# Node scores from the projected rows instead of folded weights, with one-hots built in pieces and unsplit maxima: a graph-attention and expert kernel on one core

## Chip, core and metric

One core of a Trainium2 chip runs the whole program. The metric is the device time in microseconds (us), the median of several executions. The engines are TensorE (PE), VectorE (DVE), ScalarE (ACT), GpSimd (POOL) and SyncE (SP); ScalarE's, GpSimd's and SP's queues also issue DMAs.

## The reference

```
x (1250, 512); src, dst (20000,), sorted by dst
# graph attention on _layernorm(x), 8 heads h of 64 columns
Wx    = x @ Ws[h] + Wb[h]
s     = leaky_relu(Wx[dst] @ a_w[h, :64] + Wx[src] @ a_w[h, 64:] + a_b[h], 0.2)
alpha = softmax of s over the edges with the same dst
out_h = segment_sum(alpha[:, None] * Wx[src], dst)
x     = x + concat(out_h)
# then on _layernorm(x): layernorm with gain and bias, q/k/v,
# l2-normed q and k, causal attention with 8 heads, Wo,
# 8 experts (512 -> 256 -> 512, gelu), mixed by a softmax gate
x     = x + that
```

All is float32. Products of full accuracy are made of three TensorE products of split operands: a high part (rounded), a low part (the rest), high*high + high*low + low*high.

## The kernel before, in words

The 1250 nodes are padded to ten tiles of 128 rows (`NT` = 10). The program is a row of blocks. All engines meet between two blocks.

`project_nodes` (the opening stage) norms each tile on VectorE (`norm`), transposes it on TensorE, splits it (high part on ScalarE, low part on VectorE), and multiplies it by `W` into `psW` and by `Wa` into `psS`. `Wa` is the weight matrix folded with the attention vectors: for every row of W and every head the product with `a_row`, summed over the head's 64 columns (L447 to L453; half of the products are GpSimd's, L336); `score_bias` is the same of `Wb`. `results` (L422) adds the biases and leaves a row of 512 values and 8 source scores in `row`, which SP stores to `source_table`, two tiles in flight. `flag_windows` (L245) checks the ranges of the targets. At the end the scores of all nodes are bounded (L477, L478), reduced over the partitions on GpSimd (L344), written as bfloat16 terms into the window table, and GpSimd issues the first eight gathers (`G_ahead`).

`find_maxima` does nothing for these inputs. `sum_edges` (the edge stage) works on 13 units: 12 groups of 13 tiles of 128 edges and a tail of 32 edges, which comes second. For each tile GpSimd issues an indirect DMA (`gather_tile`, L155) of the 128 source rows; buffers are reused after three units. VectorE builds one-hots of a unit (`early`: L844 the transposed one in bfloat16, L846 the other in float32), adds up the logits, and multiplies the rows by the exponentials (L875). TensorE adds the rows up by target. SP loads the unit's `window_rows` and `targets_row`, fetches and stores the sums; before that it loads six small vectors (L789, L793).

`project_heads` makes q, k and v. `attend` runs over eight heads and three chunks of query tiles. TensorE makes the scores first only for their maxima, which VectorE takes from PSUM (L1459). The maxima of a chunk are split into a high and a low part (L1464, L1465), transposed on TensorE (L1519) and put as extra rows into `QM` (L1445), so that the second scores come out with the maximum subtracted. `combine_heads` and `run_experts` follow; the change doesn't touch them.

Of the kernel before, what the change touches and what calls it, by code (L numbers as in the profile page):

```python
# [16 lines left out]
P = 128  # L17
# [3 lines left out]
D = 512  # L21
# [36 lines left out]
def build(nc, x, src, dst, Ws, Wb, a_w, a_b, ln_g, ln_b, Wq, Wk, Wv, Wo, qn_g, kn_g,  # L58
          gate_W, gate_b, W1, b1, W2, b2, out):
    ctx = ExitStack()  # L60
    with ctx:
# [41 lines left out]
        with ExitStack() as edges:  # L103
# [7 lines left out]
                          target_table, sums, added, G_ahead, gathered_ahead, G[1:3], sources, relative, iota_row, x, src, dst, Ws, Wb, a_w, a_b)  # L111
# [47 lines left out]
def project_nodes(nc, sem, bank, X, ident, masks, bases, passes, wide_range, terms, window, source_table, window_table,  # L159
                  target_table, sums, added, G_ahead, gathered_ahead, products, sources, relative, iota_row, x, src, dst, Ws, Wb, a_w, a_b):  # L160
# [3 lines left out]
    with ctx:  # L164
# [5 lines left out]
        Wa = sb("Wa", [P, KC, 2 * H])  # L170
        Wa_hi, Wa_lo = sb("Wa_hi", [P, KC, 2 * H], F32R), sb("Wa_lo", [P, KC, 2 * H], F32R)
        a_row = sb("a_row", [P, H, 2 * DH])
        ab_row = sb("ab_row", [P, H])
        Wb_row = sb("Wb_row", [P, D])
        score_bias = sb("score_bias", [P, 2 * H])
        product = [rows.rearrange("p t r -> p (t r)")[:, 0:KC * D] for rows in products]
        stats = sb("stats", [P, NT, 6])
        mean_var = sb("mean_var", [P, NT, 2])
        rstd = sb("rstd", [P, NT])
        eps = sb("eps", [P, 1])  # L180
# [7 lines left out]
        source_scores = sb("source_scores", [P, NT, H])  # L188
# [24 lines left out]
        root_ready = sem("root_ready")  # L213
        weights_ready = sem("weights_ready")
        w_hi_ready, w_lo_ready, product_ready = sem("w_hi_ready"), sem("w_lo_ready"), sem("source_product_ready")
        tile_base_ready = sem("tile_base_ready")
# [18 lines left out]
        psS = [bank[4], bank[5]]  # L235
        psB = bank[6]
        W_LOADS = H + 3

        def cast_targets(dve):
            dve.wait_ge(dst_loaded, 32)  # L240
            dve.wait_ge(numbers_ready, 1)
            nc.vector.tensor_copy(targets[:, 0:NTILES - 1], dst_all[:, :, :].rearrange("p g t -> p (g t)"))
            nc.vector.tensor_copy(targets[0:TAIL, NTILES - 1:NTILES], dst_tail[:, :]).then_inc(targets_cast, 1)

        def flag_windows(dve, step):  # L245
            dve.wait_ge(dst_loaded, 16 * 4)
# [18 lines left out]
            dve.wait_ge(tile_base_ready, 1)  # L265
# [10 lines left out]
        with nc.Block() as block:  # L276
            @block.sync
            def _(sp):
                sp.dma_start(X[:, 0:4, :], x[0:4 * P, :].rearrange("(t p) d -> p t d", p=P)).then_inc(x_loaded[0], 16)
                for h in range(H // 2):  # L280
# [4 lines left out]
                sp.dma_start(dst_tail[:, :], dst[NG * GE:E].rearrange("(p o) -> p o", o=1)).then_inc(dst_loaded, 16)  # L285
                sp.wait_ge(w_loaded, 16 * W_LOADS)
# [4 lines left out]
                sp.wait_ge(dst_loaded, 32)  # L291
                sp.dma_start(first[:, 0:NG],
                             dst[0:NG * GE].rearrange("(g e) -> g e", e=GE)[:, 0].partition_broadcast(P),
                             allow_slow_non_contiguous=True).then_inc(dst_loaded, 16)
                sp.dma_start(first[:, NG:NG + 1],
                             dst[NG * GE:NG * GE + 1].partition_broadcast(P)).then_inc(dst_loaded, 16)
# [4 lines left out]
                with sp.Fori(0, NT // 2) as j:  # L301
                    for b in range(2):
                        sp.wait_ge(row_ready, 2 * j + b + 1)
                        sp.dma_start(source_table[bass.ds((2 * j + b) * P, P), :],
                                     row[b][:, :]).then_inc(row_stored[b], 16)
# [8 lines left out]
            def _(pool):  # L314
# [12 lines left out]
                               allow_small_or_imprecise_dtypes=True).then_inc(tile_base_ready, 1)  # L327
# [5 lines left out]
                pool.wait_ge(numbers_ready, 1)  # L333
                pool.wait_ge(w_loaded, 16 * W_LOADS)
                for c in range(KC):
                    last = nc.gpsimd.tensor_tensor(product[1][:, c * D:(c + 1) * D].rearrange("p (h d) -> p h d", h=H),  # L336
# [15 lines left out]
            def _(act):  # L352
# [31 lines left out]
                for t in range(2, 4):  # L384
                    high_part(t, t % 2)
# [1618 lines left out]
```

## Time and profile before

| | |
|---|---|
| median of 3 runs | 972.33 us (972.17 to 973.79) |
| the profiled execution | 972.86 us |
| its span in the profile | 971.1 us |
| PE busy | 807.8 us, 83% |
| DVE busy | 508.2 us, 52% |
| ACT busy | 255.0 us, 26% |
| POOL busy | 374.2 us, 39% |

The profile is of one execution. Busy time leaves out instructions that only wait or issue DMAs. The shares are means over stages with different limits, so they say little about one stage. Times of rows are counted from the start of the span.

### The profile page before, as it was taken

How to read it: one execution, taken by the hardware profiler on the slowest of the kernel's cores; microseconds unless marked ns; L12 is line 12 of the kernel's file. 1: busy time of each engine (PE TensorE's matmuls, PEld its weight loads, DVE VectorE, ACT ScalarE, POOL GpSimd, SP SyncE). 2: the span in 40 equal slices, each digit the busy share in tenths (PEclk: the TensorE clock that was granted, in tenths of full speed). 3: DMA queues.
4: the chain of work that ended last, by engine and by line, in shares of the span. 5: the costliest groups of instructions: out<-in, count | busy, mean ns of one | idle time of the engine just before them, and what ended most of it. 6: DMA issues, size and time to landing. Idle time of an engine off the chain costs nothing. (4 is left out here: it accounts for less than half of the span.)

```text
span 971.1 us, 12446 instructions
## 1 busy us (share of the span) xinstructions
PE 807.8 (83%) x4239; PEld 653.2 (67%) x4239; DVE 508.2 (52%) x968; ACT 255.0 (26%) x498; POOL 374.2 (39%) x372
## 2 busy tenths in 40 slices
PE   1685089787888378997699999997899999999998
PEld 0574068676667256775467777775698788888886
DVE  6644087876768555665865555550443622222333
ACT  2010000000000323442344444445224033332231
POOL 5002557777777012100545555521102144333432
PEclk9988579998889779998699999999699999999999
DMA  9213669898888400000100000000203010111002
GB/s 251 82 45 90 192 184 308 271 292 261 294 245 234 146 1 0 0 1 2 43 1 1 1 0 1 1 1 5 90 0 90 1 38 8 43 43 43 0 1 105
DMA packets 51182, 82.84 MB, mean 85 GB/s; under 512 B 21314, under 2 KB 25410, under 8 KB 51134
## 3 DMA queue, kind: packets, MB, share of 16 engines
q0 software_dynamic: 12512, 41.61, 14.3%
q1 hardware_dynamic: 34464, 36.33, 11.6%
q10 hardware_dynamic: 4158, 4.28, 1.4%
q8 instruction: 27, 0.44, 0.2%
q14 instruction: 21, 0.17, 0.1%
HBM read 70.33 MB, written 11.88 MB: 85 GB/s over the span
## 5 line engine op out<-in xcount | busy, mean ns | idle before, releaser
L1923 DVE SCALAR_TENSOR_TENSOR X<-psum,gates,X 128x512 f32<-128x512 f32 x80 | 60.1, 751 | 145.6 <-PE psum L1955 145.6
L155 POOL DMA_INDIRECT G<-source_table,sources x109 | 114.6, 1052 | 46.3 <-issue 39.2
L938 PE MATMUL psum<-G,onehot 128*128 128x260 f32 x468 | 117.0, 414 | 10.9 <-DVE G L875 10.9
L938 PEld LDWEIGHTS psum<-G,onehot 128*128 128x128 f32 x468 | 95.7, 207 | 29.6 <-DVE G L875 13.2
L1842 POOL TENSOR_TENSOR hid_lo<-hid,hid_hi 128x1024 fp32r<-128x1024 f32 (+1 forms) x24 | 48.4, 2033 | 134.7 <-ACT hid_hi L1875 134.7
L1529 PE MATMUL psum<-Qs,K_hi 128*128 128x256 f32 (+3 forms) x176 | 89.0, 509 | 3.0 <-ACT PT L1421 2.8
L1459 DVE TENSOR_REDUCE part_max<-psum 128x1 f32<-128x512 f32 (+1 forms) x112 | 60.8, 580 | 39.5 <-PE psum L1510 34.8
L1545 PE MATMUL psum<-w_stage,Vs 128*128 128x512 f32 (+1 forms) x192 | 74.2, 482 | 0.1
L875 DVE TENSOR_TENSOR G<-G 128x512 f32<-128x512 f32 x109 | 68.7, 696 | 0.9 <-ACT G L907 0.9
L1872 ACT ACTIVATE hid<-psum,b_col 128x512 f32<-128x512 f32 (+1 forms) x48 | 29.5, 615 | 147.9 <-PE psum L1942 134.6
L1421 ACT ACTIVATE w_stage<-psum 128x512 f32<-128x512 f32 (+1 forms) x96 | 43.8, 472 | 58.5 <-PE psum L1530 58.2
L1510 PE MATMUL psum<-K_hi,Qs 128*128 128x512 f32 (+2 forms) x144 | 49.6, 397 | 10.4 <-ACT K_hi L1413 4.9
L1530 PE MATMUL psum<-queries_maxima,K_lo 128*128 128x256 f32 (+3 forms) x176 | 55.7, 322 | 0.0
L928 PE MATMUL psum<-window_rows,onehot_T 128*128 128x16 bf16 (+1 forms) x471 | 14.0, 170 | 49.5 <-DVE onehot_T L844 49.5
L1362 POOL TENSOR_SCALAR_AFFINE_SELECT PT<-PT 128x128 f32<-128x128 f32 x48 | 13.9, 297 | 92.8 <-ACT PT L1421 91.6
L1529 PEld LDWEIGHTS psum<-Qs,K_hi 128*128 128x128 f32 x176 | 34.0, 193 | 22.4 <-issue 6.8
L928 PEld LDWEIGHTS psum<-window_rows,onehot_T 128*128 128x128 bf16 (+1 forms) x471 | 13.0, 97 | 53.6 <-issue 34.6
L1545 PE MATMUL psum<-PT,Vs 128*128 128x256 f32 (+3 forms) x160 | 45.1, 397 | 0.0
L938 PE MATMUL psum<-s_then_sums_then_results,onehot 128*128 128x260 f32 (+1 forms) x160 | 41.5, 425 | 4.2 <-DVE s_then_sums_then_results L875 4.2
L155 POOL DMA_INDIRECT s_then_sums_then_results<-source_table,sources x40 | 40.0, 1001 | 12.2 <-issue 12.2
L907 ACT ACTIVATE G<-shifted 128x56 f32<-128x56 f32 (+4 forms) x19 | 4.6, 244 | 151.5 <-DVE shifted L868 151.5
L1530 PEld LDWEIGHTS psum<-queries_maxima,K_lo 128*128 128x128 f32 x176 | 34.1, 194 | 15.2 <-issue 11.5
(277 smaller groups left out, 1754.5 us busy)
## 6 DMA issues: line engine op xcount, KB each, us to landing
w_stage<-in_L_ffn_W_dram SPq DMA_DIRECT2D x16, 512.0 KB, 4.7
targets_row<-target_table SPq DMA_DIRECT2D x12, 416.0 KB, 6.6
held<-sums SPq DMA_DIRECT2D x13, 260.0 KB
sums<-flush SPq DMA_DIRECT2D x13, 260.0 KB, 3.8
sums<-zeros ACTq DMA_DIRECT2D x1, 2600.0 KB, 10.8
source_table<-row SPq DMA_DIRECT2D x10, 260.0 KB, 2.0
out_dram<-X SPq DMA_DIRECT2D x4, 512.0 KB
G<-source_table,sources POOLq DMA_INDIRECT x109, 4.5
```

The lines of the kernel that those rows point to most:

```text
L155: nc.gpsimd.indirect_dma_start(G[0:ne, t, :], None, source_table, bass.IndirectOffsetOnAxis(ap=sources[0:ne, n:n + 1], axis=0)).then_inc(g ...
L875: nc.vector.tensor_tensor(by_head(G[u % SETS]), by_head(rows_of(u, k)), G[u % SETS][0:ne, t, D:ROW].rearrange("p (h o) -> p h o", o=1).bro ...
L938: last = nc.tensor.matmul(psN[b][i], onehot[o][0:ne, t, :], G[b][0:ne, t, i * HALF:(i + 1) * HALF], start=(t == 0), stop=(t == nt - 1))
L1421: nc.scalar.activation(PT[s % 2][kt][:, lo:hi], psK[n % 2][:, lo:hi], ACT.Exp).then_inc(weighed, 1)
L1459: nc.vector.tensor_reduce(to, region[s % REGIONS][:, 0:k1 - k0], X_AXIS, ALU.max, negate=True).then_inc(maxed, 1)
L1510: last = nc.tensor.matmul(region[s % REGIONS][:, a - k0:e - k0], Q[b][:, i * P:(i + 1) * P], K_hi[b][:, a:e], start=True, stop=not diagonal)
L1529: nc.tensor.matmul(out[:, lo:hi], K_hi[b][:, kt * P:(kt + 1) * P], Q[b][:, columns], start=True, stop=False)
L1530: nc.tensor.matmul(out[:, lo:hi], K_lo[b][:, kt * P:(kt + 1) * P], QM[b][:, columns], start=False, stop=True).then_inc(keyed, 1)
L1545: last = nc.tensor.matmul(psO[s % 2][:, lo:hi], Vs[h % 2][:, kt, :], PT[s % 2][kt][:, lo:hi], start=(kt == 0), stop=(kt == KEYS[c] - 1))
L1842: nc.gpsimd.tensor_tensor(hid_lo[:, :, n0:n1], hid[s][:, :, 0:n1 - n0], hid_hi[:, :, n0:n1].bitcast(F32), ALU.subtract).then_inc(hid_lo_re ...
L1872: nc.scalar.activation(hid[s][:, f, 0:n1 - n0], psH[(FC * s + f) % NB][:, 0:n1 - n0], ACT.Gelu_apprx_tanh, bias=b1_col[:, bass.ds(FC * e + ...
L1923: nc.vector.scalar_tensor_tensor(X[:, t, :], psE[t % NO][:, :], gates[:, t, bass.ds(e, 1)], X[:, t, :], ALU.mult, ALU.add).then_inc(mixed, 1)
```

## The change

In the opening stage `Wa`, `score_bias`, `psS` and the products for them go. The bias enters by a thirteenth TensorE product of two rows of ones and the two terms of `Wb`. Tiles 2 to 9 are normed on ScalarE, which also copies the projected row out of PSUM; VectorE then multiplies that row by the attention vectors (1024 elements) and sums by head. ScalarE copies the source scores into the row. The order of work of each engine is written out over ten tiles in place of loops over pairs. The loads of `first` come ahead of the second part of x, and the stores that set the sums to zero come in ScalarE's third iteration. The low weights are made on VectorE, not on GpSimd. In the edge stage the float32 one-hots of a unit are built three tiles at a time, and the small vectors are loaded from ScalarE's queue. In the attention the maxima are no longer split; they have four rows instead of eight, and two buffers.

```
-        W_LOADS = H + 3
+        W_LOADS = H
 ...
         def cast_targets(dve):
-            dve.wait_ge(dst_loaded, 32)
+            dve.wait_ge(dst_loaded, 16 * 4)
 ...
             @block.sync (the loads of dst_all and dst_tail come ahead of this)
+                sp.dma_start(first[:, NG:NG + 1], ...).then_inc(dst_loaded, 16)
+                sp.dma_start(first[:, 0:NG], ...).then_inc(dst_loaded, 16)
                 sp.wait_ge(w_loaded, 16 * W_LOADS)
 ...
             @block.gpsimd
-                (four products of W and a_row; W_lo)
 ...
             @block.scalar
+                for r in range(2):
+                    act.dma_start(Wb_raw[r:r + 1, :], ...).then_inc(rows_loaded, 16)
                 for h in range(H // 2, H): (load W of head h)
-                act.dma_start(a_row...), act.dma_start(ab_row...), act.dma_start(Wb_row...)
+                act.dma_start(a_row...), act.dma_start(ab_row...)   # rows_loaded
+                def norm(t):
+                    act.wait_ge(shifts_made, 1 if t < 4 else 2)
+                    nc.scalar.activation(Hn[t % 2][:, :], X[:, t, :], ACT.Identity,
+                                         bias=shift[:, t:t + 1], scale=rstd[:, t:t + 1]).then_inc(normed, 1)
+                def projected_row(t):
+                    act.wait_ge(projected, t + 1)
+                    if t >= 2:
+                        act.wait_ge(row_stored[t % 2], 16 * (t // 2))
+                    nc.scalar.activation(row[t % 2][:, 0:D], psW[t % 2][:, :], ACT.Copy).then_inc(row_made, 1)
+                def source_scores(t):
+                    act.wait_ge(scored, t + 1)
+                    nc.scalar.activation(row[t % 2][:, D:ROW], scores[:, t, :, 1], ACT.Copy).then_inc(row_ready, 1)
                 roots(2, 0, 4)
+                high_part(0)
+                act.wait_ge(w_loaded, 16 * W_LOADS)
+                high_weights(0, KC // 2)
+                high_part(1)
+                high_weights(KC // 2, KC)
+                for t in range(NT):
+                    if t + 2 == 4:
+                        roots(3, 4, NT)
+                    if t + 2 < NT:
+                        norm(t + 2)
+                    if t >= 1:
+                        source_scores(t - 1)
+                    projected_row(t)
+                    if t + 2 < NT:
+                        high_part(t + 2)
+                    if t == 1: (copy the turned targets, store target_table)
+                    if t == 2: (store zeros to sums)
+                source_scores(NT - 1)
 ...
             @block.vector
+                def bias_terms():
+                    dve.wait_ge(rows_loaded, 16 * 4)
+                    dve.wait_ge(ident_ready, 2)
+                    (memset ones, a reduction for low_row, Wb_hi, Wb_terms; then weights_ready)
+                def products_of(t):
+                    dve.wait_ge(row_made, t + 1)
+                    if t >= 1:
+                        dve.wait_ge(scored, t)
+                    step(nc.vector.tensor_tensor(product[:, :, :].rearrange("p h (s d) -> p h s d", s=2),
+                                                 row[t % 2][:, 0:D] (broadcast over s), a_row..., ALU.mult))
+                def scores_of(t):
+                    nc.vector.tensor_reduce(scores[:, t, :, :], product..., X_AXIS, ALU.add).then_inc(scored, 1)
                 stats_of(0, 0, 4)
+                norm(0); norm(1); low_part(0); low_part(1)
+                low_weights()
+                bias_terms()
+                cast_targets(dve)
+                for t in range(NT):
+                    products_of(t)
+                    if t + 2 < NT:
+                        low_part(t + 2)
+                    scores_of(t)
+                    if t == 0:
+                        stats_of(1, 4, NT)
+                    if t == NT // 2:
+                        flag_windows(dve, step)
 ...
             @block.tensor
+                def project(t):
+                    pe.wait_ge(lo_ready, t + 1)
+                    if t > 0:
+                        pe.wait_ge(row_made, max(t - 1, 0))
+                    (high*W_hi, low*W_hi, high*W_lo, each KC products; tile 0 waits for the halves
+                     of W_hi, for W_lo and for the bias terms)
+                    nc.tensor.matmul(out, ones[:, :], Wb_terms[:, :], start=False, stop=True).then_inc(projected, 1)
+                for t in range(NT):
+                    project(t)
+                    if t == 0: (turn the targets)
+                    if t + 2 < NT:
+                        transpose(t + 2)
 ... sum_edges
+        ONEHOT_TILES = 3
-                    nc.vector.tensor_tensor(onehot[o][0:ne, 0:nt, :], ..., ALU.is_equal)
+                    for t0 in range(0, nt, ONEHOT_TILES):
+                        t1 = min(t0 + ONEHOT_TILES, nt)
+                        nc.vector.tensor_tensor(onehot[o][0:ne, t0:t1, :], ..., ALU.is_equal)
-                (six loads of columns on sp)
+                (the same six on act, ahead of its exponentials)
 ... attend
                     if c > 0:
-                        step(nc.vector.tensor_reduce(neg_max[:, 0:n], part[:, 0:n, 0:c + 1], X_AXIS, ALU.min))
-                    step(nc.vector.tensor_copy(max_parts[:, 0:n], neg_max[:, 0:n]))
-                    nc.vector.tensor_tensor(max_parts[:, CQ:CQ + n], neg_max[:, 0:n], max_parts[:, 0:n].bitcast(F32),
-                                            ALU.subtract).then_inc(max_split, 1)
+                        nc.vector.tensor_reduce(to_max[:, 0:n], to_part[:, 0:n, 0:c + 1], X_AXIS, ALU.min).then_inc(maxima_ready, 1)
+                    else:
+                        dve.sem_inc(maxima_ready, 1)
```

## Rows read from the trace of the kernel before

**Rows 1.** VectorE in order of time, opening stage: start us, length us, engine, line, operation.
```profile
14.23 0.98 DVE L242 CAST targets<-dst_all 128x156 f32<-128x156 int32 x1
...
15.20 9.93 DVE L447 TENSOR_TENSOR s_then_sums_then_results<-W,a_row 128x512 f32<-128x512 f32 x4
25.16 2.29 DVE L451 TENSOR_REDUCE Wa<-s_then_sums_then_results 128x32 f32<-128x2048 f32 x1
...
45.51 3.65 DVE L403 BATCH_NORM_STATS2 stats<-X 128x6 f32<-128x512 f32 x6
...
79.11 0.31 DVE L250 TENSOR_TENSOR off<-targets,first 128x156 f32<-128x156 f32 x1
...
83.65 0.21 DVE L273 SCALAR_TENSOR_TENSOR relative_targets<-first,bad,off_tail 32x1 f32<-32x1 int32 x1
...
86.98 0.29 DVE L477 TENSOR_REDUCE bound<-source_scores 128x8 f32<-128x80 f32 x1
```

**Rows 2.** TensorE in order of time, opening stage; in brackets, idle time and its releaser.
```profile
33.40 2.08 PE L511 MATMUL psum<-W_hi,HT_hi 128*128 128x512 f32 x4 [17.39 <-DVE Wa_lo L456]
...
63.19 0.74 PE L500 MATMUL psum<-ident,Hn 128*128 128x128 f32 x4
...
66.57 0.51 PE L515 MATMUL psum<-Wa_hi,HT_hi 128*128 128x16 f32 x4
...
67.83 0.75 PE L500 MATMUL psum<-ident,Hn 128*128 128x128 f32 x4
```

**Rows 3.** GpSimd in order of time, opening and edge stage.
```profile
13.85 5.83 POOL L336 TENSOR_TENSOR G<-W,a_row 128x512 f32<-128x512 f32 x4 [9.89 <-DMA Wb_row<-in_L_gnn_Wb_dram]
...
90.14 1.30 POOL L155 DMA_INDIRECT G_ahead<-source_table,sources  x1 [2.16 <-DMA source_table<-row]
...
138.53 0.94 POOL L155 DMA_INDIRECT G<-source_table,sources  x1 [7.14 <-PE psum L938]
...
141.16 2.20 POOL L155 DMA_INDIRECT G<-source_table,sources  x1 [0.30 <-issue]
143.66 0.95 POOL L155 DMA_INDIRECT G<-source_table,sources  x1 [0.30 <-issue]
...
296.15 1.50 POOL L155 DMA_INDIRECT G<-source_table,sources  x1 [0.30 <-issue]
...
312.39 0.95 POOL L155 DMA_INDIRECT G<-source_table,sources  x1 [0.30 <-issue]
```

**Rows 4.** VectorE in order of time, edge stage.
```profile
119.31 0.65 DVE L844 TENSOR_SCALAR onehot_T<-targets_row,window_rows 128x1664 bf16<-128x1664 f16 x1 [29.06 <-DMA targets_row<-target_table]
...
140.65 1.89 DVE L846 TENSOR_TENSOR onehot<-iota_row,relative_targets 128x1664 f32<-128x1664 f32 x1
142.46 4.43 DVE L875 TENSOR_TENSOR G<-G 128x512 f32<-128x512 f32 x7
```

**Rows 5.** SP's queue in order of time, start of the edge stage.
```profile
105.30 0.41 SPq L789 DMA_DIRECT2D ln_g_col<-in_L_ffn_ln_g_dram  x1
...
108.58 1.24 SPq L793 DMA_DIRECT2D kn_col<-in_L_ffn_kn_g_dram  x2
```

**Rows 6.** Stretches: us, each engine's busy us (instructions), clock, DMA share, GB/s.
```profile
150.00:200.00 50.00, 43.26 (x285) 36.09 (x284) 40.18 (x79) 1.48 (x6) 38.63 (x38) 0.93 0.89 282
...
550.00:600.00 50.00, 49.21 (x246) 36.09 (x244) 28.40 (x61) 24.83 (x57) 25.63 (x34) 1.00 0.00 1
```

**Rows 7.** ScalarE and its queue in order of time, opening stage.
```profile
12.81 0.60 ACT L366 ACTIVATE HT_hi<-psum 128x512 fp32r<-128x512 f32 x1 [0.26 <-PE psum L500]
...
17.49 1.91 ACT L379 ACTIVATE W_hi<-W 128x2048 fp32r<-128x2048 f32 x1 [1.02 <-issue]
17.52 2.76 ACTq L382 DMA_DIRECT2D sums<-zeros  x2
```

**Rows 8.** VectorE in order of time, start of the attention.
```profile
481.95 1.24 DVE L1465 TENSOR_TENSOR max_parts<-neg_max,max_parts 128x2 fp32r<-128x2 f32 x1
483.22 4.19 DVE L1436 TENSOR_TENSOR Qs<-QT,Qs 64x1280 fp32r<-64x1280 f32 x1
```

More of the change, by code:

```diff
@@ L300, in _ @@
                              src[NG * GE:E].rearrange("(p o) -> p o", o=1)).then_inc(src_loaded, 16)
[L301 to L305, printed above, removed]
+                for t in range(NT):
+                    sp.wait_ge(row_ready, t + 1)
+                    sp.dma_start(source_table[t * P:(t + 1) * P, :], row[t % 2][:, :]).then_inc(row_stored[t % 2], 16)
                 sp.wait_ge(window_ready, 1)
@@ L332, in _ @@
                 nc.gpsimd.memset(zeros[:, :], 0.0).then_inc(numbers_ready, 1)
[L333 to L336, printed above, removed]
-                                                   W[:, c, :].rearrange("p (h d) -> p h d", h=H), a_row[:, :, DH:2 * DH], ALU.mult)
-                last.then_inc(product_ready, 1)
-                pool.wait_ge(w_hi_ready, 1)
-                nc.gpsimd.tensor_tensor(W_lo[:, :, :], W[:, :, :], W_hi[:, :, :].bitcast(F32), ALU.subtract).then_inc(w_lo_ready, 1)
                 pool.wait_ge(outside_ready, 1)
@@ L454, in _ @@
-                step(nc.vector.tensor_tensor(score_bias[:, 0:H], score_bias[:, 0:H], ab_row[:, :], ALU.add))
-                step(nc.vector.tensor_copy(Wa_hi[:, :, :], Wa[:, :, :]))
-                nc.vector.tensor_tensor(Wa_lo[:, :, :], Wa[:, :, :], Wa_hi[:, :, :].bitcast(F32),
-                                        ALU.subtract).then_inc(weights_ready, 1)
-                def pair(j, first, last):
-                    if not last:
-                        for b in range(2):
-                            norm(2 * j + b + 2, b)
-                    for b in range(2):
-                        results(2 * j + b, b, j, first)
-                        if not last:
-                            low_part(2 * j + b + 2, b)
@@ new lines, in scores_of @@
+                def scores_of(t):
+                    nc.vector.tensor_reduce(scores[:, t, :, :], product[:, :, :].rearrange("p h (s d) -> p h s d", s=2),
+                                            X_AXIS, ALU.add).then_inc(scored, 1)
+                stats_of(0, 0, 4)
+                for t in range(2):
+                    norm(t)
+                for t in range(2):
+                    low_part(t)
+                low_weights()
+                bias_terms()
+                cast_targets(dve)
@@ L478, in _ @@
                 nc.vector.tensor_reduce(bound[:, H:2 * H], of_sources, X_AXIS, ALU.min, negate=True).then_inc(bound_ready, 1)
+                step(nc.vector.tensor_tensor(terms[:, :, 0:H], scores[:, :, :, 0],
+                                             ab_row[:, :].rearrange("p (o h) -> p o h", o=1).broadcast_to([P, NT, H]), ALU.add))
                 dve.wait_ge(bound_reduced, 1)
-                shift = terms[:, :, H:TERMS]
-                step(nc.vector.tensor_tensor(shift, terms[:, :, 0:H],
+                shifts = terms[:, :, H:TERMS]
```

269 lines of the change are left out of this document (113 added, 156 removed).

## The prediction, made before the changed kernel ran

> **What bounds the kernel now.** I read four things in order. The chain that ended last explains only the expert stage (738.6 to 971 us, TensorE back to back), which the change does not touch, so it is no guide here. I therefore cut the span into its stages and read each engine's order of time, then who waits for whom in the stages that the diff edits: the opening projection (0 to 86 us, its tail to 105), the edge stage (105 to 325) and the attention (460 to 680).
>
> In the opening stage VectorE is the engine to follow. From 15.2 to 33.3 us it builds `Wa`, the weights folded with the attention vectors; TensorE cannot start its first product before that [rows 1]. Then TensorE runs one tile in 4.64 us (63.19 to 67.83), 1.26 of them (66.57 to 67.83) for the twelve 16-column score products [rows 2]. The scores are complete at 86.98 us [rows 1], the first gather goes out at 90.14, eight are issued, and the edge stage starts on SP at 105.30 [rows 3, 5].
>
> In the edge stage GpSimd's queue sets the pace. From 138.53 to 312.39 us it issues 130 gathers without waiting for anyone, and VectorE waits for their data. An undisturbed gather takes 0.95 us, 1.25 from start to start, so 130 need 162.5 us; they take 174.8 with the last one's length [rows 3]. The missing 12.3 us are gathers that last longer, the ten worst 1.5 to 2.2 us. The gather of 141.16 ends 0.82 us after the one-hot instruction that began at 140.65 and held 1.89 us; the one of 143.66, under the weighting products of 0.63 us each, takes 0.95 [rows 3, 4]. Before that the stage starts late: VectorE waits until 119.31 for the row of targets, because SP first issues six small vectors (105.30 to 109.82), and GpSimd waits 7.14 us for the sum of the first unit [rows 3, 4, 5]. The DMA engines are 89% busy in 150 to 200 us [rows 6].
>
> In the attention TensorE is full in the steady state (49.2 of 50 us) [rows 6]; only the fill at its start has room.
>
> **Opening stage, the start.** `Wa` and `score_bias` go. The first product now waits for `W_hi` and, for its last third, `W_lo`. ScalarE can begin the high part when the weights have landed; it waited until 17.5 only because of the order of its queue, and GpSimd saw all eleven loads at 13.85 [rows 3, 7]. The new list of eight lacks the three that came last, but two short bias loads (about 1 us of issue) stand ahead of it; I take 12.6. High part one, high part of tile 1 (0.60 [rows 7]) and high part two, the weights' together 1.9 us, end at 15.1; the low weights, one 2048-element VectorE instruction, cost 2.3 as the reduction of that size does (25.16) [rows 1]; they now run with GpSimd idle, while the folding products next to GpSimd's took 2.5 each for 512 elements [rows 1]. So `W_lo` is there at 17.4. The bias terms (four short VectorE instructions, 1.7 by estimate: less than three 512-element ones) and the two casts (1.1 [rows 1]) follow and end at 20.2; the casts now also wait for the two loads of `first`, which moved ahead of the x loads on SP and so should be there. Tile 0 is projected at about 19.6, and VectorE takes its row at 20.3. Before, TensorE began tile 0 only at 33.4.
>
> **Opening stage, the pace.** TensorE's tile shrinks to 4.64 - 1.26 + 0.24 for the bias product (a twelfth of the large products' 2.9 us [rows 2]) = 3.6 us. VectorE loses the norm and four small result instructions, but gains a product and a reduction over 1024 elements. Between 0.63 at 512 (142.46) and 2.29 at 2048 elements (25.16) [rows 4, 1] these cost 1.2 each. The order then closes a ring over two engines: product 1.2, low part 0.6, scores 1.2, hand-over, ScalarE's copy of the source scores 0.2, ScalarE's row copy 0.6, hand-over: 4.0 us a tile. ScalarE's copy of row t+1 stands behind its copy of the scores of tile t, so this ring, not TensorE, sets the pace. Nine steps: 36 us from 20.3, to 56.3. On top of it lie four interruptions, each now inside the ring. The statistics of tiles 4 to 9 (3.65 [rows 1] and about 0.5 to gather them up, then ScalarE's root, which stands behind the copies of the targets): the second product starts at 29.1, 4.8 late. The two zero-filling DMAs on ScalarE's queue (2.76 of issue [rows 7]) in iteration 2: 0.8 after cover, but the next transposition waits for the norm behind them, another 1 or 2 (TensorE idles and some products run at 0.52 us each, as at 33.40, instead of 0.24). The window flags (79.11 to 83.86, 4.8 [rows 1], GpSimd's reduction among them) between iterations 5 and 6: 3.8, since only the 0.9 of ScalarE's hand-over covers them. The row stores share the DMA engines with the 2.6 MB of zeros, issued in the middle of the loop instead of ahead of it: I add 1. Last product at 67 to 68, plus 2.5 for product and scores: 70 against 86.98. What follows (reduction, all-reduce, store of the last row, eight gathers, the change of stage) keeps its length; ScalarE's last copy adds 0.3 and the ab_row addition runs under the all-reduce. Term: -17 us. Bounds: -20 if the interruptions overlap better, -10 if the row stores wait for the zeros and the clock falls at each pause.
>
> **Edge stage, the vectors.** The six issues leave SP (4.5 us [rows 5]) for ScalarE's queue, where their 4.5 us and the table load end near 111, before the first exponential at about 118. Targets arrive 4.5 earlier, the first unit's sum too, less 0.4 for the cut one-hots; GpSimd's wait of 7.14 has that much room. Term: -4.1 (bounds -3 and -5).
>
> **Edge stage, the one-hots.** Twelve instructions of 1664 elements become five each (four of 384, one of 128). VectorE pays about 0.4 us per unit, hidden, since a unit's gathers take 16.25 and VectorE works under 13. The ten long gathers after 138.53 (141.16 with 2.20 first, 296.15 with 1.50 last [rows 3]) cost 9.4 us over 0.95 each. A piece holds 0.5 us, like a weighting product, under most of which gathers run at 0.95. Bounds: 0 and -9.4; I take -7.5, nearer to the second because the 0.63 us products are the nearest row. The Trainium skill ("SBUF — State Buffer", Who interferes with whom) says that a VectorE instruction with two SBUF inputs contends with GpSimd instructions that read SBUF, but gives as inferred that `tensor_tensor` leaves descriptor generation alone. By the latter this term would be 0; the rows show the gather held to the end of such an instruction [rows 3, 4].
>
> **Attention.** Per chunk the copy and the subtraction of `max_parts` go (0.2, and from 0.2 to 1.24 us [rows 8]), in 24 chunks, hidden in the steady state by TensorE. On the fill path they fall twice: 0.8 and 0.4. The third one's 1.24 ends under GpSimd's split of the keys and pushes `stage(1)` into the same conflict, 4.19 us for 1280 elements where 2048 take 2.3 undisturbed [rows 8, 1]; if it slips ahead, that instruction is over before TensorE comes to need it. Bounds -1.2 and -3.5 (with 2.3 of the 4.19 won); I take -2.
>
> **Sum.** -17 - 4.1 - 7.5 - 2 = -30.6 on the profiled execution's 972.86 us (span 971.1): 942.3; the median of the runs shown is 0.5 lower. Forecast 942.
>
> **Rivals.**
> A. The one-hot pieces give nothing, because the DMA engines (89% [rows 6]) take over as the bound, or because each piece holds a gather again. For it: each of two requests can meet a piece; against: data moved per unit is unchanged, and at 16.25 instead of 17.5 us per unit the share would be 0.95. Time 942.3 + 7.5 = 949.8. By the skill's inferred exemption of `tensor_tensor` from descriptor stalls the time would be this too.
> B. The opening ring is slower than drawn: zeros against row stores, targets late, lower clock. -10 instead of -17: 949. With A: 957.
> C. The ring turns more smoothly and all bounds fall well: -20, -5, -9.4, -3.5: 935.
> D. The other side: TensorE pauses 0.4 us in each 4.0 us tile and stays at the half clock, 1.2 GHz. At 33.40 four products take 2.08 us, 0.52 each instead of 0.24 [rows 2], so a tile takes twice 3.6, 7.2, and ten take 32 us more than in my ring: the opening loses 15 instead of gaining 17, against 13.6 gained elsewhere: 974. It decides once a tile costs over 7 us. Against it: TensorE runs at a mean clock of 0.93 while 87% busy [rows 6].
> E. The change does nothing: only if each stage is reset by something later; no row shows such a barrier apart from the stage ends themselves. 972.
>
> **How the numbers follow.** Forecast case (936 to 946) 0.56, A 0.14, B 0.15, A with B 0.06, C 0.06, D 0.02, E 0.01. The range 934 to 953 holds the first three and most of C: about 0.87 by these cases. Differences under 0.2% (2 us) can't be told from none here; faster 0.96, same 0.01, slower 0.03.
>
> **What would show it.** First large product at 14 us; a spacing of 4.0 us between the 1024-element products; scores complete near 70; the edge stage on SP near 87 to 88 and its first target row 4.5 us sooner after that; no gather over 1.5 us under a one-hot; the gathers' run of 130 in 165 to 168 us; the expert stage as long as before. I am wrong if the ring's step exceeds 5 us, if VectorE waits longer for gathered rows though they are issued faster, or if TensorE is no longer full in the attention's steady state.

## The result and the profile after

The changed kernel takes 941.28 us, the median of 4 runs (940.02 to 943.90), against 973.06 (972.17 to 974.71) for the kernel before on the same chip: a ratio of 0.9675, with an interval of 0.9647 to 0.9703. Its profiled execution took 942.49 us with a span of 940.74 (before 972.86 and 971.10). The forecast was 942.0.

The span cut at the events that part the stages (us; the prediction's terms beside):

| stretch, up to | before | after | difference | predicted |
|---|---|---|---|---|
| first gather issued | 90.14 | 70.21 | -19.9 | -17 |
| 28th gather (after the first unit's sum) | 138.53 | 113.37 | -5.2 | -4.1 |
| last gather issued | 312.39 | 282.99 | -4.2 | -7.5 |
| first product of the attention | 463.59 | 434.24 | 0.0 | 0 |
| first transposition of the expert stage | 738.68 | 707.03 | -2.3 | -2 |
| end of the span | 971.10 | 940.74 | +1.3 | 0 |

The differences sum to -30.4, where -30.6 was forecast. The total fits much better than its parts: the opening gave 3 us more (2.9), the one-hots 3.3 less.

VectorE in order of time in the opening, after:

```profile
14.84 2.29 DVE L448 TENSOR_TENSOR W_lo<-W,W_hi 128x2048 fp32r<-128x2048 f32 x1 [0.26 <-ACT W_hi L364]
...
18.32 0.22 DVE L242 CAST targets<-dst_all 128x156 f32<-128x156 int32 x1
...
19.76 1.23 DVE L454 TENSOR_TENSOR products<-row,a_row 128x1024 f32<-128x1024 f32 x1 [1.16 <-ACT row L370]
...
22.76 3.65 DVE L427 BATCH_NORM_STATS2 stats<-X 128x6 f32<-128x512 f32 x6
...
27.62 1.22 DVE L454 TENSOR_TENSOR products<-row,a_row 128x1024 f32<-128x1024 f32 x1
...
41.93 1.22 DVE L454 TENSOR_TENSOR products<-row,a_row 128x1024 f32<-128x1024 f32 x1 [3.24 <-ACT row L370]
...
53.53 1.22 DVE L454 TENSOR_TENSOR products<-row,a_row 128x1024 f32<-128x1024 f32 x1
...
57.37 1.23 DVE L454 TENSOR_TENSOR products<-row,a_row 128x1024 f32<-128x1024 f32 x1 [0.76 <-ACT row L370]
...
61.20 1.23 DVE L454 TENSOR_TENSOR products<-row,a_row 128x1024 f32<-128x1024 f32 x1 [0.76 <-ACT row L370]
...
66.96 0.28 DVE L481 TENSOR_REDUCE bound<-scores 128x8 f32<-128x80 f32 x1
```

The folding of 9.93 us is gone [rows 1], the 1024-element product begins at 19.76 and returns every 3.83 us in the undisturbed part (57.37 to 61.20). Each return ends a wait for ScalarE's row (L370), so the ring is there as drawn. The reduction before the gathers starts at 66.96, not 86.98. The cast that took 0.98 us beside a working GpSimd [rows 1] takes 0.22.

TensorE in the same stage:

```profile
13.53 1.19 PE L521 MATMUL psum<-W_hi,HT_hi 128*128 128x512 f32 x2 [0.87 <-ACT W_hi L364]
...
45.03 1.91 PE L521 MATMUL psum<-W_hi,HT_lo 128*128 128x512 f32 x4
...
48.47 0.50 PE L524 MATMUL psum<-Wb_terms,ones 2*128 2x512 f32 x1
...
52.34 0.49 PE L524 MATMUL psum<-Wb_terms,ones 2*128 2x512 f32 x1
...
61.32 1.07 PE L521 MATMUL psum<-W_hi,HT_lo 128*128 128x512 f32 x4
```

The first large product is 20 us earlier than the one of 33.40 [rows 2]. Four products take 1.91 us at 45.03, behind a pause, and 1.07 at 61.32: the granted clock is 0.50 in 45.0 to 46.9 and 1.00 in 61.3 to 62.4, so the one stretch runs at 1.2 GHz and the other at 2.4. There are two such stretches here (45.0 to 48.4 and 55.5 to 58.8); the kernel before has one too, with a granted clock of 0.57 in 49 to 57. From the bias product of one tile to that of the next (48.47 to 52.34, at a clock of 1.00) TensorE needs 3.87 us.

ScalarE and its queue, around the zeros:

```profile
30.86 1.28 ACTq L402 DMA_DIRECT2D sums<-zeros  x2
...
34.98 0.60 ACT L370 ACTIVATE row<-psum 128x512 f32<-128x512 f32 x1 [0.20 <-DMA source_table<-row]
...
41.30 0.60 ACT L370 ACTIVATE row<-psum 128x512 f32<-128x512 f32 x1 [2.37 <-DMA source_table<-row]
42.27 0.81 ACT L355 ACTIVATE Hn<-X,mean_times_rstd,rstd 128x512 f32<-128x512 f32 x1
```

Issuing the zeros costs ScalarE 1.28 us, not 2.76 [rows 7]. But the copy of a later row waits 2.37 us for the store that frees its buffer, and the product of 41.93 comes after 3.24 us of idle time.

GpSimd, and below it VectorE, in the edge stage after:

```profile
70.21 1.30 POOL L155 DMA_INDIRECT G_ahead<-source_table,sources  x1 [2.27 <-DMA source_table<-row]
...
113.37 0.94 POOL L155 DMA_INDIRECT G<-source_table,sources  x1 [1.62 <-PE psum L942]
114.62 1.09 POOL L155 DMA_INDIRECT G<-source_table,sources  x1 [0.30 <-issue]
116.01 1.33 POOL L155 DMA_INDIRECT G<-source_table,sources  x1 [0.30 <-issue]
117.64 1.44 POOL L155 DMA_INDIRECT G<-source_table,sources  x1 [0.30 <-issue]
...
282.99 0.94 POOL L155 DMA_INDIRECT G<-source_table,sources  x1 [0.30 <-issue]
```

```profile
94.33 0.65 DVE L835 TENSOR_SCALAR onehot_T<-targets_row,window_rows 128x1664 bf16<-128x1664 f16 x1 [24.05 <-DMA targets_row<-target_table]
...
115.50 2.16 DVE L839 TENSOR_TENSOR onehot<-iota_row,relative_targets 128x384 f32<-128x384 f32 x5
117.58 2.53 DVE L868 TENSOR_TENSOR G<-G 128x512 f32<-128x512 f32 x4
```

From first gather to first one-hot it is 24.12 us (70.21 to 94.33), before 29.17 [rows 3, 4]; GpSimd waits 1.62 instead of 7.14 us. The run of 130 gathers, length of the last included, takes 170.6 us, not 174.8 [rows 3]. No gather is as long as 2.20 us any more (the longest is 1.44), but 11 last over 1.25 (before 12). One of them, of 117.64, ends at 119.08: 0.82 us after the end of the first weighting product (117.58, its 0.68 long). The gather of 116.01 ends at 117.34, likewise 0.82 us after the end of the second one-hot piece (116.52).

Stretches of after, then the one of before that answers to the last: us, busy us (instructions) of TensorE, its weight loads, VectorE, ScalarE, GpSimd, then clock, DMA share, GB/s:

```profile
130.00:180.00 50.00, 42.77 (x299) 35.75 (x298) 37.94 (x86) 1.48 (x6) 38.42 (x39) 0.97 0.90 295
520.00:570.00 50.00, 49.21 (x246) 36.10 (x244) 26.93 (x52) 25.38 (x59) 24.94 (x34) 1.00 0.00 1
724.50:744.50 20.00, 19.58 (x68) 14.50 (x67) 12.64 (x19) 0.00 (x0) 0.00 (x0) 0.83 0.00 1
```

```profile
756.00:776.00 20.00, 19.47 (x74) 14.66 (x73) 13.18 (x20) 0.00 (x0) 0.11 (x1) 0.91 0.00 1
```

The DMA share is 0.90 for 0.89 before, and TensorE is as full in the attention as it was [rows 6]. The last row and the one of before hold the loss of 1.3 us in the expert stage, which the change does not touch: the granted clock is 0.83 where it was 0.91, over the same 20 us of that stage. The kernels of the experiments below, with the same code there, have 232.2 to 233.8 us in this stage.

VectorE, then TensorE, at the start of the attention after:

```profile
451.16 1.49 DVE L1437 TENSOR_TENSOR Qs<-QT,Qs 64x1280 fp32r<-64x1280 f32 x1
```

```profile
447.84 0.79 PE L1510 MATMUL psum<-K_hi,Qs 128*128 128x512 f32 x1 [3.09 <-DVE part_max L1460]
```

and TensorE before, at the same product:

```profile
478.42 0.80 PE L1510 MATMUL psum<-K_hi,Qs 128*128 128x512 f32 x1 [4.04 <-DVE part_max L1459]
```

The 4.19 us instruction takes 1.49 [rows 8], and the pause in the fill is shorter by 0.95 us. They are the two places that the forecast named.

Of two experiments below some executions were slow, with the lowest clocks of their kernel (three of 12 with one tile per piece, one of 12 with an instruction between the trains, which is the profiled one, so that only its lengths on GpSimd and VectorE are read): their medians are those of the others.

### The profile page after: what moved, and what is told of

It reads as the page before. It is cut to its first block and busy times, and to the rows that moved or that the text cites. A ratio compares the mean times of both kernels' runs of the same rounds, so it can differ in the third digit from the quotient of the medians.

```text
span 940.7 us, 12133 instructions
## 1 busy us (share of the span) xinstructions
PE 803.5 (85%) x4129; PEld 642.8 (68%) x4129; DVE 494.4 (53%) x935; ACT 267.2 (28%) x527; POOL 357.0 (38%) x367
## 5 line engine op out<-in xcount | busy, mean ns | idle before, releaser
L942 PE MATMUL psum<-G,onehot 128*128 128x260 f32 x468 | 119.9, 422 | 9.3 <-DVE G L868 9.3
L155 POOL DMA_INDIRECT G<-source_table,sources x109 | 109.9, 1008 | 41.2 <-issue 39.6
L942 PEld LDWEIGHTS psum<-G,onehot 128*128 128x128 f32 x468 | 98.4, 212 | 28.2 <-DVE G L868 10.7
L1842 POOL TENSOR_TENSOR hid_lo<-hid,hid_hi 128x1024 fp32r<-128x1024 f32 (+1 forms) x24 | 48.4, 2030 | 136.1 <-ACT hid_hi L1875 136.1
L1529 PEld LDWEIGHTS psum<-Qs,K_hi 128*128 128x128 f32 x176 | 34.3, 195 | 22.6 <-ACT w_stage L1422 7.3
L1422 ACT ACTIVATE PT<-psum 128x256 f32<-128x256 f32 (+1 forms) x80 | 30.7, 394 | 47.1 <-PE psum L1530 47.1
```

Of the source, the lines that this page charges most:

```text
L155: nc.gpsimd.indirect_dma_start(G[0:ne, t, :], None, source_table, bass.IndirectOffsetOnAxis(ap=sources[0:ne, n:n + 1], axis=0)).then_inc(g ...
L942: last = nc.tensor.matmul(psN[b][i], onehot[o][0:ne, t, :], G[b][0:ne, t, i * HALF:(i + 1) * HALF], start=(t == 0), stop=(t == nt - 1))
L1422: nc.scalar.activation(PT[s % 2][kt][:, lo:hi], psK[n % 2][:, lo:hi], ACT.Exp).then_inc(weighed, 1)
L1529: nc.tensor.matmul(out[:, lo:hi], K_hi[b][:, kt * P:(kt + 1) * P], Q[b][:, columns], start=True, stop=False)
```

## The experiments

**One-hots whole again.** The changed kernel with one instruction per unit.

```
-        ONEHOT_TILES = 3
+        ONEHOT_TILES = 13
```

> The changed kernel with the one-hots of a unit built in one instruction again. Theory: a gather that starts under such an instruction waits until it ends. The run of 130 gathers takes about 174 us again instead of 170.6, with gathers of 1.5 to 2.2 us, and the kernel 945 us (0.971 of before). Rival (the pieces give nothing, and the 4.2 us between the two runs came from elsewhere, such as the phase in which units start): no change from 941, and the run of gathers stays near 170.6.

946.03 us, ratio to before 0.9731 (0.9705 to 0.9756). GpSimd and VectorE at the place of 116.01 above:

```profile
116.49 2.19 POOL L155 DMA_INDIRECT G<-source_table,sources  x1 [0.30 <-issue]
```

```profile
115.98 1.88 DVE L839 TENSOR_TENSOR onehot<-iota_row,relative_targets 128x1664 f32<-128x1664 f32 x1
117.78 4.42 DVE L868 TENSOR_TENSOR G<-G 128x512 f32<-128x512 f32 x7
```

The gather is held to 118.68, 0.82 us behind the one-hot's end, and the run of 130 takes 174.1 us, near the 174.8 of before. So cutting the one-hots does bring something, 3.5 us in this run; rival A as a whole falls. The other kernels agree: the three with whole one-hots (before, this one, and the one with the new opening alone) have runs of 174.1 to 175.2 us, the eight with three tiles to a piece 168.7 to 172.4.

**One tile per piece.** If shorter pieces are better, the shortest should win.

```
-        ONEHOT_TILES = 3
+        ONEHOT_TILES = 1
```

> The changed kernel with one tile per one-hot instruction, 13 instead of 5 a unit. Theory (a gather waits for the end of the instruction that is running, so the shorter the better): no stall under a one-hot over 0.25 us; about 2 us fewer in the run of gathers, 939 us. Rival (what costs is VectorE's reading as such, however cut): stalls under one-hots add up to the same 3 us as with three tiles, 941 or, with 1 us more of VectorE a unit, up to 943.

The expectation was badly wrong. 975.11 us (9 runs, 972.38 to 982.35), ratio 1.0046 (1.0023 to 1.0069): slightly slower than before, and 33.8 over the changed kernel. GpSimd, then VectorE:

```profile
117.28 1.00 POOL L155 DMA_INDIRECT G<-source_table,sources  x1 [0.30 <-issue]
118.58 5.93 POOL L155 DMA_INDIRECT G<-source_table,sources  x1 [0.30 <-issue]
...
135.09 5.73 POOL L155 DMA_INDIRECT G<-source_table,sources  x1 [0.30 <-issue]
```

```profile
116.78 2.71 DVE L839 TENSOR_TENSOR onehot<-iota_row,relative_targets 128x128 f32<-128x128 f32 x13
119.40 4.30 DVE L868 TENSOR_TENSOR G<-G 128x512 f32<-128x512 f32 x7
123.61 0.21 DVE L858 TENSOR_TENSOR logit<-psum,G 128x48 f32<-128x48 f32 x1
```

The gather of 118.58 begins under the 128-element pieces and ends at 124.51, 0.81 us after the last of seven weighting products (123.70). It is not held by one instruction but by the whole unbroken train of twenty with both inputs in SBUF; the first that reads PSUM (L858) stands behind them. Seven gathers of the run of 130 are held so, for 5.7 to 6.5 us; the run takes 201.6 us, 31.0 more than with three tiles, and these seven hold 35.7 of the 38.8 us by which its gathers exceed 0.95 each. The Trainium skill ("SBUF — State Buffer", Who interferes with whom) says of VectorE's two-port modes that whoever issues first has the shared ports for the whole instruction, and that `tensor_tensor` with both inputs in SBUF contends with GpSimd's reads; this trace has a wait of 5.93 us across instructions of 0.3 to 0.7, and the measurement decides.

Not every gather among these pieces is caught, and the moment decides too. Of the 22 that begin among them, eight were held to the end of their train (the seven, and one of 1.51 us ahead of the run of 130); each had begun within 0.01 us of the start of a piece. Eight that began 0.05 to 0.15 us after one ended 0.82 us behind that single piece, in 0.96 to 1.06 us. Six took 0.95; they had begun as close to a piece's start as the held ones, but there the piece took 0.31 to 0.32 us in place of 0.29.

**Two tiles per piece.**

```
-        ONEHOT_TILES = 3
+        ONEHOT_TILES = 2
```

> The changed kernel with two tiles per one-hot instruction (256 columns, 0.34 us from start to start). Theory (the long catch needs instructions closer together than 0.47 us): either as with three tiles, 941 us and no gather over 1.5 us, or as with one, up to 979; I lean to the long catch being there, at 60 to 40. Rival (the cost falls smoothly with the size): between 939 and 941.

940.75 us, 0.9663 (0.9649 to 0.9677). The long catch that I leaned to was not there: no gather lasts over 1.25 us, the run takes 167.9. Against three tiles that is 2.6 us less in the run and 0.5 in the medians, which these intervals can't tell apart; and as the kernels with three tiles have runs down to 168.7 us, that two tiles are better is not shown. No gather was held to the end of a train with pieces of 256 or 384 elements. Whether that is the size or the moment is open: in this trace, as in those of the eight kernels with three tiles, no gather began within 0.01 us of a piece's start.

**An instruction of another kind between.** One tile per piece, and a reduction of two elements behind the pieces, its result unused.

```
-        ONEHOT_TILES = 3
+        ONEHOT_TILES = 1
...
+                    nc.vector.tensor_reduce(between[:, :], iota_row[:, 0:2], X_AXIS, ALU.add)
```

> One-hots of one tile as in the run that took 979 us, but with one reduction over two columns (one input) between a unit's thirteen one-hots and the weighting products. Theory (a gather caught by short two-input instructions stays caught through the unbroken row of such instructions and is freed by the first of another kind): the catches of 5.7 to 6.5 us shrink to at most 2.8, the run of 130 gathers from 201.6 to about 180, the kernel to 950 or so. Rival (it is freed only by an instruction that reads PSUM, or by VectorE pausing): still 5.7 us and more, 979.

971.97 us (11 runs), 0.9983 (0.9955 to 1.0011); no gain near the expected one, and the run of 130 takes 203.3 us. GpSimd, then VectorE:

```profile
118.73 2.32 POOL L155 DMA_INDIRECT G<-source_table,sources  x1 [0.30 <-issue]
121.35 3.97 POOL L155 DMA_INDIRECT G<-source_table,sources  x1 [0.30 <-issue]
```

```profile
117.52 2.71 DVE L840 TENSOR_TENSOR onehot<-iota_row,relative_targets 128x128 f32<-128x128 f32 x13
120.15 0.14 DVE L845 TENSOR_REDUCE between<-iota_row 128x1 f32<-128x2 f32 x1
120.22 4.29 DVE L870 TENSOR_TENSOR G<-G 128x512 f32<-128x512 f32 x7
```

The same train without its first product:

```profile
120.81 3.69 DVE L870 TENSOR_TENSOR G<-G 128x512 f32<-128x512 f32 x6
```

The first gather is let go at 121.05, 0.82 us after the one-hots' train: another kind of instruction does end the hold. But the next gather is caught by the weighting train and ends at 125.32, 0.81 us behind it. The hold is split, not shortened. So a train of 512-element products can catch as well: ten gathers of this trace were held by one (3.97 to 4.57 us), and each had begun 0.54 us after the start of a product (121.35 for 120.81), just ahead of its end. In the changed kernel six gathers began 0.53 to 0.54 us after the start of a product and took 0.97 us, so the moment alone does not settle it either.

**The columns back on SP.**

```
 @block.sync
+                (the six loads of columns, ahead of the edge stage's own)
 @block.scalar
-                (the same six; the wait for them)
```

> The changed kernel with the six small vectors loaded from SP's queue again. Theory: the first row of targets comes 4.5 us later after the start of the stage, GpSimd waits some 6 to 7 us for the first unit's sum instead of 1.6, 946 us. Rival (the first unit's 5.2 us came from the earlier gathers or the shorter one-hots): under 2 us of loss, 943 or less.

946.33 us, 0.9727 (0.9704 to 0.975): 5.05 over the changed kernel. Its 28th gather on GpSimd:

```profile
117.47 0.94 POOL L155 DMA_INDIRECT G<-source_table,sources  x1 [6.29 <-PE psum L941]
```

The wait of 6.29 us is back, and the gather goes out 4.1 us later than in the changed kernel. The profiled span is 3.6 us longer; what the medians show beyond that is within their intervals of some 2 us either way.

**The maxima split again.** The attention of before in the changed kernel (its last store counts on an existing semaphore).

```
-        part, neg_max in two buffers; to_max read by the transposition
+        part, neg_max once; copy to max_parts and subtraction, eight rows
```

> The changed kernel with the attention of before, maxima split into two parts (one semaphore of the stage is shared to make room). Theory: only the fill of the attention is longer, by 2.3 us, the steady state as long: 943.5 us, the conflict of 4.2 us in the second head's split back. Rival (TensorE hides it all, and the 2.3 us are clock phases): 941.

943.49 us, 0.9702 (0.9678 to 0.9727), 2.2 over the changed kernel, but the two intervals overlap. VectorE at the place of 451.16 above:

```profile
452.14 4.17 DVE L1439 TENSOR_TENSOR Qs<-QT,Qs 64x1280 fp32r<-64x1280 f32 x1
```

The long instruction is back. From the first product of the attention to the first transposition of the expert stage its profile has 274.5 us, where the changed kernel has 272.8 and the kernel before 275.1: 1.7 of the 2.3 us are shown by removal. The other kernels with unsplit maxima lie between 271.6 and 273.2 us, the one with the new opening alone and split maxima at 274.6.

**The old opening in the changed kernel, and the new one alone in the kernel before.**

```
-        def project_nodes(...): (of the one)
+        def project_nodes(...): (of the other)
```

> The changed kernel with the opening stage of before; the other three edits stay. Theory (stages add up, each mark moves by its own): 20 us back, 961 us, 0.988 of before. Rival (part of the opening's gain is returned later, or the other edits rest on it): under 958 or over 965.

> The kernel before with only the new opening stage (one semaphore of the attention is shared to make room). Theory: 20 us less than before, 953 us (0.9795). Rival (the opening's gain is partly eaten by the unchanged edge stage's start): 956 or more.

963.88 us (0.9909, 0.9894 to 0.9923) and 952.62 us (0.9793, 0.9778 to 0.9808). The opening is worth 22.6 us taken out and 20.4 us put in (20.7 and 21.0 in the profiled spans). Their first gathers go out at 90.72 and 70.86 us, so its gain arrives whole; nothing later resets it (rival E).

**The zeros ahead of the loop.**

```
                 high_weights(KC // 2, KC)
+                (wait for numbers_ready; the two stores of zeros to sums)
                 for t in range(NT):
...
-                    if t == 2: (the same)
```

> The changed kernel with the zero-filling stores issued right after the high weights, ahead of ScalarE's loop. Theory (2.4 us of waiting for a row store behind the zeros, and TensorE's clock falling in that pause): the fifth row copy no longer waits for a store, the scores are complete 2 to 3 us sooner, 938.5 us. Rival (the second part of x and the first rows now wait behind the zeros instead): no gain, 941 or above.

938.88 us, 0.965 (0.963 to 0.9669), as expected; the interval overlaps that of the changed kernel, so the gain is read from the trace. The fifth and sixth product on VectorE:

```profile
39.99 1.23 DVE L453 TENSOR_TENSOR products<-row,a_row 128x1024 f32<-128x1024 f32 x1 [0.76 <-ACT row L370]
...
43.83 1.23 DVE L453 TENSOR_TENSOR products<-row,a_row 128x1024 f32<-128x1024 f32 x1 [0.76 <-ACT row L370]
```

The wait of 3.24 us is gone and the spacing is 3.84 there too. The zeros' issue now delays the second product by 0.9 us (28.48 for 27.62), so that of the 2.8 us won here 1.9 remain; the first gather goes out at 68.41, 1.8 us sooner.

**The window flags after the scores.** GpSimd's two reductions over partitions change places.

```
-                    if t == NT // 2:
-                        flag_windows(dve, step)
...
                 (the two reductions to bound)
+                flag_windows(dve, step)
```

> The changed kernel with the window flags after the bounds, beside the last row's store and the first gathers, and the order of GpSimd's two all-reduces turned. Theory (the 4.8 us stand inside the ring of the opening loop): first gather 3.8 us sooner, 937.5 us. Rival (TensorE's own pace or the store of the last row hides them): under 1 us of gain.

941.48 us, 0.9655 (0.9628 to 0.9682): missed. The first gather comes 2.5 us sooner, at 67.74, but the store of the window table goes out on SP later than in the changed kernel (72.01, there 69.86):

```profile
72.01 0.39 SPq L303 DMA_DIRECT2D window_table<-window  x1
```

The first gather of the edge stage gains only 1.05 (86.20 for 87.25). That the stage change waits for this store is the likely reason; the last experiment bears on it.

**The row's copy ahead of the scores' copy on ScalarE.**

```
+                    projected_row(t)
                     if t >= 1:
                         source_scores(t - 1)
-                    projected_row(t)
```

> The changed kernel with ScalarE's copy of the projected row ahead of its copy of the previous tile's scores. Theory (a ring of VectorE and ScalarE sets the 3.84 us between products): the spacing falls to TensorE's pace or VectorE's 3.1, at most to 3.6, and the first gather comes 1 to 2 us sooner. Rival (TensorE with the 0.42 us bias product needs as much, 3.87 us a tile): the spacing stays at 3.8 to 3.9 and VectorE waits for the row instead, first gather within 0.5 us of 70.2.

940.51 us, 0.9674 (0.9658 to 0.969). It tests what sets the ring's pace. On VectorE:

```profile
53.98 1.22 DVE L454 TENSOR_TENSOR products<-row,a_row 128x1024 f32<-128x1024 f32 x1
...
57.16 1.23 DVE L454 TENSOR_TENSOR products<-row,a_row 128x1024 f32<-128x1024 f32 x1
```

3.18 us instead of 3.84: the copy behind the other was in the ring. But this pace holds only where TensorE has got ahead while VectorE did something else, here the window flags: TensorE needs 3.87 us a tile (48.47 to 52.34 in the changed kernel), no less than the old ring. And VectorE waits 4.21 us for the row before the product of 43.03, 3.24 in the changed kernel; of the gain only 1.0 us reaches the first gather.

**The zeros early and the flags in two halves.** The first half (what GpSimd's reduction needs) stands ahead of the loop, the second behind the window table.

```
                 cast_targets(dve)
+                widths(dve, step)          (the first seven instructions of flag_windows)
...
                 split_terms(nc, step, terms, window, rest).then_inc(window_ready, 1)
+                flag_windows(dve, step)    (the rest)
```

> The changed kernel with the zeros early and the window flags cut in two: the first half (1.7 us) ahead of the loop, where VectorE waits for the first row, the second (3 us) after the window terms. Theory: 2.5 us from the zeros and 3 to 4 us from the flags, since neither the window terms nor the gathers wait for them now, first gather at 64 to 65, 935 us. Rival (what held the change of stage in the earlier flags kernel is not the window table): first gather as early, the edge stage not, 938.

937.18 us, 0.9616 (0.9598 to 0.9634): the shortest median here, though 935 was expected and the interval touches that of the zeros moved alone. Its first gather on GpSimd:

```profile
64.15 1.30 POOL L155 DMA_INDIRECT G_ahead<-source_table,sources  x1 [2.29 <-DMA source_table<-row]
```

6.1 us sooner than in the changed kernel, and the edge stage starts 6.1 sooner too (81.11), with the window table's store ahead of the second half of the flags. The run of 130 takes 172.4 us, 1.8 longer, with 17 gathers over 1.25 us for 11. Which gathers meet which VectorE instructions shifts with every edit ahead of them (the runs of the kernels with three tiles differ by 3.7 us); here that takes part of the gain back.

## Why the prediction was right, and where its parts were not

**The opening, -19.9 for -17.** Right in mechanism: the start was forecast to the half microsecond (first large product 14, measured 13.5; first row product 20.3, measured 19.76), the ring at 4.0 measured 3.83. The casts cost 0.35 where I took 1.1; GpSimd is idle there. The ten products follow from rows: 19.76, eight steps of 3.83, a last one of 3.24 (no low part stands between), and the interruptions, 4.0 for the statistics (27.62 - 19.76 - 3.83), 2.8 for the zeros, 3.9 for the flags, make 64.3, and the last product begins at 64.44. The forecast says 67 to 68, but its own terms (20.3, 36, 4.8, 0.8, 1 to 2, 3.8 and 1) add up to 67.7 to 68.7; the sum was 0.7 too short. Against these terms the last product is 3.3 to 4.3 us early: the start gave 0.5, the steps 2.1, the statistics 0.8, zeros and row stores together up to 1.0 (2.8 for 2.8 to 3.8), and the flags took 0.1 more. Of those 2.8 most is a wait for a row store, not ScalarE's issue. TensorE's own tile was underestimated: it takes 3.87 us (48.47 to 52.34), not 3.6, as the bias product takes 0.49 us (0.43 until the next product), not 0.24. That is no shorter than the ring's 3.83, so "this ring, not TensorE, sets the pace" is right only by a hair, and a shorter ring alone would have gained little, as the kernel with the row's copy first shows. Rival D, the half clock, shows only in two patches of some 3.4 us. The row that the forecast took for it, 2.08 us for four products at 33.40 [rows 2], stands in a stretch with a granted clock of 1.00 (33.4 to 35.5), so why it is slow is open.

**The vectors, -5.2 for -4.1.** Right: by removal 5.05 in the medians, 4.1 of it at the 28th gather. The rest came with the opening: with the new opening alone, the first gather and the 28th are 46.91 us apart (70.86 to 117.77), 1.5 less than in the kernel before. The reason was not followed.

**The one-hots, -4.2 for -7.5.** This is the term that was mis-sized. The 1.9 us hold under a whole one-hot went, as said. What failed is "a piece holds 0.5 us, like a weighting product, under most of which gathers run at 0.95". The gathers that no longer meet a whole one-hot meet the weighting products and the pieces instead and take up to 1.44 us (117.64 above). The 130 gathers can be sorted by the VectorE instruction that ended 0.82 us ahead of them. Before, ten ended so behind a whole one-hot and had 9.3 us above 0.95 each, and eight behind a weighting product, with 1.8. After, ten ended behind a piece, with 2.2 us, and 21 behind a weighting product, with 4.6. So the pieces gave 7.1 us, near the forecast, and the weighting products took 2.8 of it back, the term that had been put at nothing. Over the whole run what exceeds the undisturbed 0.95 and its 0.30 fell from 12.6 to 8.4 us, not to 5.1, and the run of 170.6 us lies outside the 165 to 168 that was named as a sign. Two tiles to a piece come to 5.7, three tiles in the kernel with the row's copy first to 6.5. The measured value lies between rival A and the forecast. By the inference in the Trainium skill ("SBUF — State Buffer", Who interferes with whom) that `tensor_tensor` leaves descriptor generation alone the term would have been 0; measured by removal it is 3.5 in the run and 4.75 in the medians.

**The attention, -2.3 for -2.** Right, at both places named; 1.7 of it is shown by removal.

**Expert stage, +1.3 for 0.** Not foreseen: a lower granted clock (0.83 for 0.91 over 20 us). It cancels the last part of the surplus.

That the total came within 1 us was luck: opening, vectors and attention gave 4.4 us more than forecast, one-hots and expert stage 4.6 less, and the opening's terms had been added up 0.7 short. The range of 934 to 953 would have held either alone.

**What stays open.** Why one gather is held through a whole train of such instructions while most are let go after one. Pieces of 128 elements have done it, and products of 512. The held gathers began within 0.01 us of the start of a piece or 0.54 us after the start of a product, but others that began there were let go. No gather met a piece of 256 or 384 elements at its start in the nine kernels with them, so it is not shown that these sizes are safe. Whether the train must be unbroken was tried only at one place.

## What to carry to other kernels

Where GpSimd's gathers set the pace, it matters how long a VectorE instruction with two SBUF inputs lasts, but also how it stands among its like and at what moment a gather meets it: cutting 1664 elements to 384 won 3.5 us in the run of 130 over the uncut one; cutting to 128 cost 31 over 384. Try two or three sizes on the chip and read the longest gather, not the mean. When a hold is cut away, look at what the gathers meet next. When two engines hand each other one tile in turn, write the ring down with every instruction that stands in it, beside the time that TensorE needs for a tile, then look at what interrupts it; each interruption (zeros, flags) was worth 2 to 4 us and moved away easily. But follow what is late next: the flags behind the scores won little, as the window table came behind them; in two halves around both, the edge stage began 4.2 us sooner than with the zeros moved alone (81.11 for 85.32).

## What the runs showed of the hardware

A held gather ends 0.81 or 0.82 us after the end of the VectorE instruction or train that held it, in all six cases followed here, whether the gather took 1.33 or 5.93 us. A cast of 156 elements takes 0.22 us with GpSimd idle (18.32) and 0.98 with GpSimd at work [rows 1, 3]. The bias product, with two rows contracted and 512 columns, takes 0.49 us by the record (52.34) and 0.43 until the next product (59.86 to 60.29), where a large product of 512 columns with 128 rows takes some 0.26 (1.07 for four). ScalarE's norm with a scale and a bias for each partition takes 0.81 us for 512 elements, its plain copy out of PSUM 0.60. And with a store of 2.6 MB on ScalarE's queue the ring on VectorE stands still for 3.24 us behind a row store of SP's queue; with the zeros earlier it does not. That they share the DMA engines is the likely way, and was not tested by itself.
